# Image patches as the held operand, one product per group, in an eight-core token, attention and feed-forward kernel

**Profile.** How to read it: one execution, slowest core, us unless ns; L and a number is a source line. 1 busy time by engine, 2 the same in 40 slices (tenths; PEclk the granted TensorE clock), 3 DMA queues, 4 the chain that set the end, 5 groups by cost and what they waited for, 6 DMA issues and landing times.

```text
span 105.8 us, 1725 instructions; the slowest of 8 cores (101.4 to 105.8 us)
## 1 busy us (share of the span) xinstructions
PE 88.9 (84%) x567; PEld 51.8 (49%) x567; DVE 64.1 (61%) x232; ACT 39.6 (37%) x115; POOL 33.0 (31%) x66
## 2 busy tenths in 40 slices
PE   5999799999989997974599899999996679997600
PEld 2492565767736775733333465646352524474400
DVE  5836824703660374499874595398689986236572
ACT  0526222600143547701334668175564231121310
POOL 7103410000060438995002501000300534067660
PEclk9999999999999999999655999999999955555555
DMA  2978000000000034443333100000000000000001
GB/s 54 243 170 319 15 0 0 0 6 0 0 3 0 19 97 109 111 101 89 90 83 88 49 8 0 8 0 0 6 0 0 3 0 0 0 0 12 0 12 26
DMA packets 7034, 4.55 MB, mean 43 GB/s; under 512 B 2220, under 2 KB 6761, under 8 KB 7026
## 3 DMA queue, kind: packets, MB, share of 16 engines
q1 hardware_dynamic: 5842, 3.52, 12.7%
q10 hardware_dynamic: 576, 0.62, 2.4%
q0 software_dynamic: 608, 0.31, 1.3%
HBM read 2.11 MB, written 0.14 MB: 21 GB/s over the span
## 4 chain that ended last, share of the span: by engine, by line
PE 63%; DVE 20%; ACT 8%; issue 4%; POOL 2%; DVEq 0%; POOLq 0%
PE bank L1478 10%; PE bank L1732 5%; PE bank L1738 4%; PE bank L1488 3%; PE bank L1761 3%; PE bank L1835 3%; PE bank L1775 3%; DVE mx L1200 2%; PE bank L1844 2%; ACT probs L701 2%; PE bank L1505 2%; PE bank L1709 2%; PE bank L1543 2%; PE bank L1520 2%; PE bank L1828 2%
## 5 line engine op out<-in xcount | busy, mean ns | idle before, releaser
L595 POOL TENSOR_TENSOR rs<-var,half_neg 128x4 f32<-128x4 f32 (+1 forms) x8 | 9.3, 1171 | 22.9 <-DVE var L1301 18.7
L1478 PE MATMUL bank<-idle 128*128 128x512 bf16 x33 | 13.9, 560 | 1.2 <-DVE idle L973 1.2
L834 ACT ACTIVATE pT<-bank 128x512 f32<-128x512 f32 x16 | 9.2, 590 | 7.0 <-PE bank L1738 7.0
L627 POOL DMA_DIRECT2D kstack<-parts x16 | 8.3, 530 | 4.6 <-ACT parts L793 4.5
L1200 DVE TENSOR_REDUCE mx<-bank 128x4 f32<-128x512 f32 (+1 forms) x12 | 8.0, 684 | 2.3 <-PE bank L1713 2.3
L595 POOL TENSOR_TENSOR rstd<-var,half_neg 128x4 f32<-128x4 f32 x4 | 4.0, 1010 | 16.1 <-DVE var L1029 10.1
L1738 PE MATMUL bank<-qstack,kstack 99*128 99x512 bf16 (+1 forms) x16 | 7.1, 446 | 0.0
L1732 PE MATMUL bank<-masks_sb 128*128 128x512 bf16 x16 | 7.1, 444 | 0.0
L1709 PE MATMUL bank<-kstack,qstack 96*128 96x64 bf16 (+1 forms) x64 | 5.0, 216 | 2.3 <-DVE mx L1200 1.5
L1478 PEld LDWEIGHTS bank<-idle 128*128 128x128 bf16 x33 | 3.6, 127 | 6.2 <-issue 4.5
L649 POOL DMA_DIRECT2D qstack<-mpartsT x3 | 1.8, 613 | 13.6 <-ACT mpartsT L827 13.6
(11 more groups left out here) (245 smaller groups left out, 200.7 us busy)
## 6 DMA issues: line engine op xcount, KB each, us to landing
qstack<-parts SPq DMA_DIRECT2D x24, 66.0 KB, 2.6
k<-in_c SPq DMA_DIRECT2D x1, 522.5 KB
masks_f<-in_masks SPq DMA_DIRECT2D x1, 264.0 KB, 3.8
kstack<-parts POOLq DMA_DIRECT2D x16, 16.5 KB, 2.4
text<-in_txt ACTq DMA_DIRECT2D x2, 128.0 KB, 5.0
tokw_sb<-in_tokw ACTq DMA_DIRECT2D x1, 224.0 KB, 3.2
tokw_sb<-in_tokw SPq DMA_DIRECT2D x1, 192.0 KB, 4.6
kA<-in_ca SPq DMA_DIRECT2D x1, 136.0 KB, 5.2
```

The lines of the kernel that those rows point to most:

```text
L595: return pool.tensor_tensor(rs, var, half_neg[0:rows, 0:n], ALU.pow)
L627: pool.dma_start(kstack[b][in_stack(i)], parts[b][0:P:2, part, QH:PCOLS]).then_inc(keys_in[b], 16)
L834: act.activation(pT[b % 2][:, n, :], banks[2 + n % 2][:, :], ACT.Exp).then_inc(s_ex, 1)
L1478: pe.matmul(bank[:, :], idle[:, 0:P], idle[:], start=True, stop=True)
```

**Starting point.**

- time, median of 2 runs: 111.88 us (111.17 to 112.6)
- the profiled execution's own time: 107.61 us
- its span, slowest core (core 6): 105.8 us (cores: 101.4 to 105.8)
- PE busy: 88.9 us (84%), 567 products
- DVE, ACT, POOL busy: 64.1, 39.6, 33.0 us
- chain that ended last: PE 63%, DVE 20%, ACT 8%, issue 4%, POOL 2%
- filler products (L1478): 33, 13.9 us busy, 9.8% of the chain

**Computes.**

```python
def reference(x, txt, ...):                       # x (32,1,64,64), txt (32,128,64)
    p = unfold(x, 64, 25, 64, 12)                 # (32, 4, 1600): 4 patches per image
    h = gelu(p @ tok_weight + tok_bias)           # (32, 4, 64)
    h = concatenate([h, txt], axis=1)             # (32, 132, 64)
    n = layernorm(h)
    q, k, v = n @ Wq.T, n @ Wk.T, n @ Wv.T
    h = h + softmax(q @ k.T) * 64**-0.5 @ v
    return h + ffn(layernorm(h))

def ffn(x):                                       # 4 heads of 16, 4 experts each
    sx = einsum('bsh,ndh->bnsd', x, hl_w) + hl_b
    q = einsum('bnsd,neod->bneso', sx, wq)        # per expert
    k, v = sx @ wk.T, sx @ wv.T                   # per head
    att = softmax(q @ k.T * 4 + causal)
    out = where(sx == 0, 0, att @ v)              # (b, n, s, 4*16)
    gs = softmax(out @ gate_w + gate_b)
    mixed = sum over experts of out * gs
    resid = sx[arange(4), arange(4)]              # head n of batch row n, for all rows
    f = layernorm(mixed + resid) * ln_g + ln_b
    f = layernorm(fc2(relu(fc1(f))) + f)          # * fnorm_g + fnorm_b
    return f * softmax(f @ fgate_w.T) per head
```

**Patch.** The token products hold the patches (16 columns) and stream the weights (64 columns), one accumulation of 13 taps for each group, with the bias as a 14th product of one row; the result is already laid out by token, so a transpose and a copy go. The host lays the patches out by group and tap. The token steps are done for each group by itself. Group 1's steps move behind group 0's heads. Loads, and the order of all engines, are written anew. The filler products go, except 36 of 128 columns at the start.

```diff
-            sp.dma_start(xs2[:], x).then_inc(s_x_in, 16)
-            sp.dma_start(tokw_sb[:, TAPS_A:PW2, :], ...)
-            sp.dma_start(k64[:, 0:N64_EARLY], ...)
-            sp.dma_start(kA[:, 0:NA_EARLY], ...)
...
+                sp.dma_start(xs2[:, 0], x[:, 0]).then_inc(s_x_in[0], 16)
+                sp.dma_start(tokw_sb[:, 0:TAPS_A, :], ...)
+                sp.dma_start(kA[:, 0:NA_EARLY], ...)
+                sp.dma_start(xs2[:, 1], x[:, 1]).then_inc(s_x_in[1], 16)
...
-            act.dma_start(tokw_sb[:, 0:TAPS_A, :], ...)
-            act.dma_start(text[:, group(0), :], ...)
-            act.dma_start(text[:, group(1), :], ...)
-            act.dma_start(kA[:, NA_EARLY:NA], ...)
+                act.dma_start(text[:, group(0), :], ...)
+                act.dma_start(k64[:, 0:N64_EARLY], ...)
+                act.dma_start(tokw_sb[:, TAPS_A:PW2, :], ...)
...
-            act.activation(tokT[:], banks[7][0:D, 0:TK], ACT.Gelu, bias=w("tok_b"))
-            act.activation(tok[:], banks[7][0:TG, P:P + GROUPS * D]..., ACT.Copy)
-            act.activation(warm[:, 2:3], warm[:, 0:1], ACT.Exp)
+            def tok_gelu(g):
+                act.wait_ge(s_conv, g + 1)
+                act.activation(tok[:, g], conv_out(g), ACT.Gelu).then_inc(s_ka, 1)
...
-            keep_warm(WARM["inputs"], banks[5])
-            for i in range(PW2):
-                mm = pe.matmul(banks[7][0:D, 0:TK], tokw_sb[:, i, :], xs2[:, :, i:i + HSTEP * (NTOK - 1) + 1:HSTEP], ...)
+            def conv(g, a, b):
+                for i in range(a, b):
+                    pe.matmul(conv_out(g), xs2[:, g, i, :], tokw_sb[:, i, :], start=(i == 0), stop=False)
+                if b == PW2:
+                    pe.matmul(conv_out(g), w("ones")[0:1], w("tok_row")[0:1], start=False, stop=True)
```

TensorE's order, before and after, up to the first rows:

```diff
-    fillers x7, conv (both groups), aq*ak, token transposes, fillers x5
-    turn_tokens(0), make_z(0), make_v(0), k_xn turns, fillers x2, z and v of tokens
-    scores(0), tok_scores(0), turn_tokens(1), turn4(0), turn(0), make_z(1), make_v(1)
-    weigh(0), filler, tok_turn(0), ffn_tables, tok_weigh(0), residual_weights, fillers x6
-    turn2(0), tok_turn2(0), heads_of(0), tok_heads(0), fillers x3
-    project(0), project(1), fillers x2, tok_scores(1), scores(1), project(2)
-    project_values, turn4(1), turn(1), project(3), pass1(0, 0), tok_turn(1), weigh(1), ...
+    first_fill(36), aq*ak, conv(0), turn_tokens(0), conv(1) taps 0 to 6
+    make_z(0), tok_turn1(0), make_v(0), tok_z(0), scores(0), tok_scores(0)
+    conv(1) taps 7 to 12, turn(0), tok_v(0), turn4(0), weigh(0), tok_turn(0)
+    residual_weights, tok_weigh(0), turn2(0), ffn_tables, heads_of(0), tok_turn2(0)
+    tok_turn1(1), tok_heads(0), project(0), project(1), project(2)
+    turn_tokens(1), tok_z(1), project(3), make_z(1), scores(1), tok_v(1), tok_scores(1)
+    project_values, make_v(1), pass1(0, 0), turn4(1), tail_scores(0), tok_turn(1), ...
```

More of the change, by code:

```diff
@@ L159 @@
 M4 = Marks("high rest mid low")
[L162 to L174, removed]
+KP = Marks("xT z v")
+KV = Marks("ns xc sq var xn xTe xTo xTt ze zo v blk")
 KPG = Marks("scores turn av turn2 hl")
@@ L364, in fusion_kernel @@
         s_mk = sem("s_mk")
-        s_x_in = sem("s_x_in")
+        s_fc_in = sem("s_fc_in")
+        s_x_in = [sem(f"s_x_in{g}") for g in range(GROUPS)]
         s_w_in = [sem(f"s_w_in{h}") for h in range(2)]
@@ L560, in gather_h1, with finished @@
                     sp.dma_start(h1c[n:n + 1, 0:B, :], h1k[n:TG:NTOK, 0, :]).then_inc(s_h1_in, 16)
[L562 to L567, removed]
+            def finished():
+                sp.wait_ge(s_c_out, 16 * (CGROUPS + 1))
+            load_front()
+            load_rest()
+            gather_tokens()
@@ L569, in _ @@
+            gather_text()
+            send_parts(0)
+            send_parts(1)
+            send_parts(2)
+            send_parts(3)
+            send_out(0)
+            send_out(1)
+            send_out(2)
+            send_out(3)
+            finished()
         @block.gpsimd
         def _(pool):
[L571 to L574, removed]
@@ L583, in _, with constants @@
[L583 to L590, removed]
+            def constants():
+                for last in (sq1[:, :, D], sq2[:, :, D], k_sq[:, :, D], k_sq2[:, :, D]):
+                    pool.memset(last, 1e-5).then_inc(s_eps, 1)
+                for last in (ysq[:, :, :, HD], ysq2[:, :, :, HD]):
+                    pool.memset(last, 1e-8).then_inc(s_eps, 1)
+                pool.memset(half_neg[:], -0.5).then_inc(s_eps, 1)
+                pool.memset(v_all[:, :, D:VC], 1.0).then_inc(s_init, 1)
+                pool.memset(k_v[:, :, D], 1.0).then_inc(s_init, 1)
+                pool.memset(k_z[:], 0.0).then_inc(s_init, 1)
+                pool.memset(k_pT[:], 0.0).then_inc(s_init, 1)
+                pool.memset(o_tiles[:, TAIL_TILE], 1.0).then_inc(s_init, 1)
+                pool.memset(om[:, 1, :, NE], 0.0).then_inc(s_init, 1)
+                pool.memset(h1c[:, B, :], 0.0).then_inc(s_init, 1)
+                pool.memset(wres[:], 0.0).then_inc(s_init, 1)
+                pool.memset(va[:], 1.0).then_inc(s_zero, 1)
+                pool.memset(va_t[:], 1.0).then_inc(s_zero, 1)
@@ L649, in send_maxima, with zeros @@
                 pool.dma_start(dst, mpartsT[b][:]).then_inc(max_in[b], 16)
+            def zeros():
+                pool.wait_ge(s_hlc, 1)
+                pool.wait_ge(s_kag, KAG.at(0, "sx"))
+                pool.tensor_scalar(nz[:].rearrange("p b t -> p (b t)"), sxT[:, 0:B * S], 0.0, 0.0, ALU.is_equal, ALU.is_equal).then_inc(s_nz, 1)
+            constants()
+            rs1(0)
+            rs_tok1(0)
+            rs_tok1(1)
+            rs2(0)
+            rs_tok2(0)
+            rs1(1)
+            zeros()
@@ L663, in _ @@
             send_maxima(2)
-            for point in range(LAST_POINT + 1):
-                run_steps(point, {"deviation1": c_deviation1, "deviation2": c_deviation2, "affine": c_affine})
+            c_deviation1(0)
+            c_deviation1(1)
+            c_deviation1(2)
+            c_deviation1(3)
+            c_deviation2(0)
+            c_deviation2(1)
+            c_affine(0)
+            c_deviation2(2)
+            c_affine(1)
+            c_deviation2(3)
+            c_affine(2)
+            c_affine(3)
@@ L667, in _, with load_front @@
         @block.scalar
         def _(act):
[L669 to L672, removed]
+            def load_front():
+                act.dma_start(text[:, group(0), :], txt[:, group(0), :]).then_inc(s_txt[0], 16)
+                act.dma_start(k64[:, 0:N64_EARLY], c64[:, 0:N64_EARLY]).then_inc(s_k64, 16)
+                act.dma_start(tokw_sb[:, TAPS_A:PW2, :], tokw[:, TAPS_A:PW2, :]).then_inc(s_w_in[1], 16)
@@ new lines, in _ @@
+            load_gelu()
+            square1(0)
+            tok_gelu(0)
+            turned(0)
+            z_out(0)
+            v_out(0)
+            exps(0)
+            probs_turned(0)
+            probs_turned4(0)
+            tok_gelu(1)
+            tok_probs(0)
+            tok_turned(0)
+            square2(0)
+            turned2(0)
+            square1(1)
+            tok_square2(0)
+            load_exp()
+            tok_xn2_turned(0)
+            sx_out(0)
+            tok_sx(0)
@@ L956, in _ @@
+            high(0)
+            mid(0)
+            high(1)
+            turned(1)
+            mid(1)
+            high(2)
+            high(3)
+            z_out(1)
+            mid(2)
             exps(1)
-            split(2)
+            tok_probs(1)
+            mid(3)
             values_out()
+            tail_queries(0)
+            v_out(1)
+            tok_turned(1)
             probs_turned4(1)
-            tok_probs(1)
+            exp_tail(0)
+            tail_probs(0)
             probs_turned(1)
-            split(3)
@@ L963, in _ @@
-            row0()
-            row1()
-            row2()
-            row3()
-            last_row()
-            for point in TAIL_POINTS:
-                token_part(point)
+            m_out(0)
+            tail_queries(1)
+            exp_tail(1)
+            tail_probs(1)
+            exp_main(0, 0)
+            exp_main(0, 1)
+            tail_queries(2)
+            tok_square2(1)
+            m_out(1)
+            square2(1)
+            exp_main(0, 2)
+            exp_main(0, 3)
+            exp_tail(2)
@@ new lines, in _ @@
+            tail_probs(2)
+            exp_main(1, 0)
+            tail_queries(3)
+            m_out(2)
+            exp_main(1, 1)
+            tok_xn2_turned(1)
+            tile_out(0)
+            exp_main(1, 2)
+            exp_main(1, 3)
+            exp_tail(3)
+            turned2(1)
+            tail_probs(3)
+            exp_main(2, 0)
+            c_gexp(0)
+            exp_main(2, 1)
+            exp_main(2, 2)
+            tile_out(1)
+            c_square1(0)
+            tile_out(TAIL_TILE)
@@ new lines, in _ @@
+            exp_main(2, 3)
+            m_out(3)
+            c_gexp(1)
```

(280 more changed lines are left out.)

615 lines of the change are left out of this document (168 added, 447 removed).

**Estimate beforehand.** Bound by a chain across engines up to the rows' first pass, then by TensorE, with a chain again in the last 20 us. 1.7 + 1.5 + 1.0 - 0.5 - 1.0 = 2.7, near 1 more: 111.9 to 108.2 us, range 103.5 to 113.5.

**After the run.** The kernel now needs 6.7% less time.

| | before | after |
|---|---|---|
| median time | 111.22 us (10 runs, 106.95 to 112.6) | 102.05 us (11 runs, 99.4 to 104.28) |
| ratio | | 0.933, 95% interval 0.917 to 0.949 |
| mean span of a core, over all executions | 103.7 us | 97.5 us |
| mean span of the slowest of the 8 cores | 107.3 us | 100.2 us |

The kernel is 6.7% faster. The spans of before are those of nine executions beside the first experiments. The profiled execution of after (103.17 us) is one of its longer ones, so only stretches are compared between the traces, and mostly on core 0.

What follows compares the result with a forecast made beforehand.

Steps and rivals of the forecast that it cites:

- The shared rows' z and v products, 1.7 us, leave the chain: Ahead of group 0's attention output: the products, 0.85 and 0.85 us, move behind group 0's heads, where TensorE has room.
- 1 us from earlier text and the skipped transpose: Ahead of the first scores: first group's text asked for first, tokens skip a transpose and a copy; estimated 1 us.
- two table loads of ScalarE: At the split projections: two more table loads lie beside the shared rows' later work, for which about 1 us is given back.
- The end gives about 1.5 of the fillers' 2.4 us.: Last 20 us: five filler products, 0.97 and 1.40 us, go and the next step starts sooner; about 1.5 us off.
- A group's patch products are about 3.4 us, of which 0.5 stick out.: Token patches: 26 products a group, both about 6.8 us against 3.01; group 1's, put into waits, add 0.5 us.
- The nearest form: Price for the patch products: 8 products with 16 columns held and 65 streamed took 1.05 us.
- The shared rows' later work gives back 1 us at the projections.: At the split projections: the shared rows' later work takes VectorE and ScalarE, giving back about 1 us.
- Near 1 us more from the reordered rows.: In the rows: their new order takes off near 1 us, beyond the 2.7 us summed for the chain.
- The way to the other side: no fillers, more waits, the clock falls, 115 us.: Rows' phase: an 8 us full-clock stretch could run at half clock, kernel 115 us; slower by over 2%: 0.17.
- The row that showed TensorE busy 7.13 of 10 us and then a clock of 0.66: Profile row behind the clock risk: without fillers, such gaps were said to come more often.

Runs made afterwards that it cites:

- the first experiments: Beside the kernel before (108.71 us): end fillers out, 110.03; all fillers but the first seven out, 110.34; patch products alone, 110.7; kernel after with the Gelu moved, 100.87 us.
- four others with the same front: Kernel before with end fillers out (110.03 us), new end without fillers (104.94), 13 fillers added at the rows' entry (107.31), or the last two together (104.12).

**Why the prediction had the sign right, the size too small and the places wrong.**

Forecast were 3.7 us less (111.9 to 108.2); by the ratio on the same 111.9 it is 7.5 us less. The main cause of the measured outcome (102.05 against 111.22 us, ratio 0.933) is the new order of the engines, in two places. At the end of the kernel the new order, put into the old program and with the five filler products there gone, gave 104.94 against 108.79 us (ratio 0.978) and shortened the last stretch from 21.4 to 17.8 us; the fillers alone account for 1.3 us of that. At the entry of the rows of the expert attention TensorE's granted clock stays at 1.00 where it had fallen to 0.50; the old program with nothing but 13 idle products added in its waits there ran in 107.31 against 108.79 us (ratio 0.973). Both together gave a ratio of 0.962 and 4.4 of the 6.2 us by which the change shortens the mean core.

- **"The shared rows' z and v products, 1.7 us, leave the chain", and 1 us from earlier text and the skipped transpose.** The steps did come sooner: the first scores at 13.5 us in place of 16.4. The step that failed is that a chain up to the first projection carries its gain to the end. The projections started at 31.1 us, in place of 31.6 in the kernel before and 32.0 to 32.4 in four others with the same front. On the way, two table loads of ScalarE (1.28 us each), which the forecast had put beside the projections, held the attention's output, and on five of eight cores heads and projections ran at a granted clock of 0.50. And a gain there is not passed on: with the two loads out of the way the attention took 0.8 us less up to its second normalization, and the mean core was 0.2 us shorter (97.3 against 97.5). The 1.7 us themselves were read on core 6, which ran that stretch at a slow pace: from the first of these products to the next step it took 1.85 us, and core 7 of the same execution 0.97.
- **"The end gives about 1.5 of the fillers' 2.4 us."** As a term of the stretch it was near: without the five fillers alone it was 1.3 us shorter. In the time it did not show: that kernel took 110.03 against 108.71 us, with the mean core at 103.4 against 103.7 and a front that was later on some cores in steps that were not changed. What the forecast left out is the order of VectorE there, which now takes the two-tile group's hidden layer ahead of the last group's mix; VectorE starts it 1.1 us behind the first layer, and not 2.5. With fillers out and order changed the stretch is 3.1 us shorter, twice the term, of which the stretch ahead of it takes back 0.9.
- **"A group's patch products are about 3.4 us, of which 0.5 stick out."** The size of a group was too large: 1.8 to 3.2 us on the eight cores. The nearest form it was worked out from, 1.05 us for 8 products, was again a row of core 6; on core 7 and five others the same 8 took 0.63 us. The step "it costs 0.5 us" failed as a statement on the product's form: put alone into the old program it gave a ratio of 1.032 (110.7 against 108.71 us) and a mean core 2.1 us longer, since the product of the attention's weights stands behind the patches and holds the first variance. The change pays less only because it reorders these steps too. The new form is a cost that the order hides, no source of gain.
- **"The shared rows' later work gives back 1 us at the projections."** Half right. The stretch from the first projection to the first pass grew by 3.0 us, and the one from there to the first values shrank by 5.5 us, as the same work stands in TensorE's waits. That this is what keeps the clock is argued from the 13 idle products, which kept it at 1.00 in the old order.
- **"Near 1 us more from the reordered rows."** A term without a row behind it. It stood for the real cause, and the two places measured 4.4 us. That the sum had the right sign owes something to luck: most of what it counted lay in the front, and most of what was measured did not.
- **The way to the other side: no fillers, more waits, the clock falls, 115 us.** The mechanism is real and the fear was justified in the old order: without its fillers behind the first seven that program had the clock at 0.50 between 30 and 35 us on six of eight cores and ran at a ratio of 1.021. But the forecast took it as a risk of the change only. The row that showed TensorE busy 7.13 of 10 us and then a clock of 0.66 showed a loss that the kernel before already paid, and that real work in those waits would take away. In the new program the low stretch lies at 20 to 37 us. It is not free there: on core 0 TensorE is busy 5.93 of 10 us from 20 to 30, but 6.32 of 7 from 30 to 37, at 0.50, and the step from the second normalization to the first projection grew from 3.2 to 5.1 us, with more work in it. From 40 to 80 us the clock is 0.99 or 1.00 on all eight cores.

What stays open: 1.8 us of the mean core's gain, for which the earlier start of the first values is the candidate that no experiment isolated. The slowest core also stands closer to the mean now (2.7 us above it, 3.6 before). The traces show where the old unevenness arises: from the first scores to the second normalization's turn the kernel before takes 10.6 to 14.8 us on its eight cores, with the same steps on each, and the kernel after 12.4 us on seven and 13.4 on one. In the old program with both places mended, the three cores that took 14.9 to 15.2 us there had spans of 100.4 to 102.3 us, and the two that took 10.6 had 95.4 and 95.9. What decides which cores run that stretch slowly is not shown.

**What to carry to other kernels.**

Ask of every low clock in the profile which wait came before it and which work comes behind it: real work moved from a busy stretch into those waits fills them, and idle products in them can pay too (here a ratio of 0.973 by themselves, though only 0.5 us of the mean core once the end was mended). Judge filler products by where they stand: at the end they only took time (1.3 us of the last stretch), ahead of the projections they kept the clock. And do not carry a gain along a chain past the next stage without a row that shows what that stage waits for: of 2.9 us won in the first 16 us, 0.5 to 1.3 were left at 31 us. Before a price is taken from a row, compare the same row on another core: two prices of this forecast came from a core that ran slowly just there.

**What was not expected of the hardware.**

Filler products of the same form ran at the same slow pace under two different granted clocks. In the kernel before, on core 6, five of 512 columns took 2.31 us from 8.19 us on with the granted clock at 1.00; on core 0 five took 2.32 us with it at 0.50.

The timeline, core 0 and then core 6, and the windows of the same two cores:

```profile
8.66 2.32 PE L1478 MATMUL bank<-idle 128*128 128x512 bf16 x5
...
8.19 2.31 PE L1478 MATMUL bank<-idle 128*128 128x512 bf16 x5
```

```profile
8.00:10.00 2.00, 1.80 (x7) 0.62 (x7) 1.33 (x5) 1.22 (x2) 0.66 (x1) 0.50 0.92 326
...
8.00:10.00 2.00, 2.00 (x7) 0.59 (x5) 1.32 (x5) 1.68 (x3) 0.84 (x1) 1.00 0.92 325
```

Later, at 33.11 us on core 6, three took 0.82 us. The slow pace lasts on core 6 through the attention, still with the recorded clock at 1.00. Eight products of 16 held and 65 streamed columns took 1.05 us there (27.14 us) and 0.63 on core 7, whose clock is recorded at 1.00 as well; TensorE of core 6 shows no wait at all from 20 to 30 us. Core 7's timeline, then the windows of core 6 and core 7:

```profile
23.24 0.63 PE L1580 MATMUL bank<-v_all,k_pT 128*16 128x65 f32 x8
```

```profile
20.00:30.00 10.00, 10.00 (x42) 6.96 (x41) 3.88 (x17) 1.69 (x7) 0.71 (x1) 1.00 0.01 2
...
20.00:30.00 10.00, 8.62 (x53) 5.24 (x52) 4.33 (x18) 3.11 (x11) 1.79 (x2) 1.00 0.01 2
```

Core 6 takes 14.8 us from the first scores to the second normalization's turn, core 7 10.6. In the front the pace of the products tells more than the record of the clock.
